# Selective scan: who takes a chunk's sums out of PSUM, and who adds the two directions

### Which function is being tuned?

```python
def _selective_scan(u, delta, A, Bm, Cm, Dv):
    def step(h, inps):
        u_t, dt, B_t, C_t = inps
        dA = jnp.exp(dt[:, :, None] * A)
        h = dA * h + (dt * u_t)[:, :, None] * B_t[:, None, :]
        y = jnp.einsum('bdn,bn->bd', h, C_t) + Dv * u_t
        return (h, y)
...
flat = xc.reshape(b, d, L)
flipped = xc[:, :, ::-1, ::-1].reshape(b, d, L)
xl = jnp.swapaxes(jnp.concatenate([flat, flat, flipped, flipped], axis=1), 1, 2)
...
y = _selective_scan(xl, delta, A, Bm, Cm, Dp)
...
yh = jnp.transpose(y1 + y2 + y3 + y4, (0, 2, 3, 1))
```

### Which lines change?

VectorE no longer touches the chunk's sums. ScalarE takes them out with copies (`keep_y`), placed in its program around the carries of the next chunk's first group. In the second sweep TensorE starts each bank with the first sweep's output, read from `YF` and multiplied by an identity that moves it to the other half of the partitions, written in reversed pixel order (`begin_y`); the bank then holds the sum of both sweeps, and ScalarE copies it back reversed. The first sweep's output is now stored with the partition halves changed back, as two copies of 64 partitions each. The first `add` of a bank always accumulates.

```diff
--- before.py
+++ after.py
@@ -963,7 +963,6 @@
 
                 PROJECT_AHEAD, DELTA_PE, TURN_PE = 6, (5, 8, 11), (13, 16, 19)
                 DELTA_DVE, DU_POOL = (8, 11, 15), (8, 11, 15)
-                Y_DVE = (1, 2)
                 TURN_B_PE = 4
 
                 def at(n):
@@ -1121,18 +1120,20 @@
 
                     def add(m, j):
                         z, g, half, k = at(m)
-                        first = z >= NSC and g == 0 and half == 0 and j == 0 and k != 1
                         last = g == NGN - 1 and half == 1 and j == GN - 1 and k > 0
                         for h in range(2):
                             ins = pe.matmul(PS[side(1 - h), Y_BANK[k], HT * half:HT * half + HT], w("ident", 64 * h, 64 * h + 64)[side(h), :],
-                                            H[side(h), m % GROUP, j, FIRST:FIRST + HT], start=first, stop=last)
+                                            H[side(h), m % GROUP, j, FIRST:FIRST + HT], start=False, stop=last)
                         return ins
 
-                    def times_d(z, k):
+                    def begin_y(z, k):
 
                         for h in range(2):
-                            pe.matmul(PS[side(1 - h), Y_BANK[k], 0:SW], DD[side(h), TILE_OF[k], :], pixels(U, z, k)[side(h), :],
-                                      start=True, stop=False)
+                            y = PS[side(1 - h), Y_BANK[k], 0:SW]
+                            if z < NSC:
+                                pe.matmul(y, DD[side(h), TILE_OF[k], :], pixels(U, z, k)[side(h), :], start=True, stop=False)
+                            else:
+                                pe.matmul(y[:, ::-1], w("ident", 64 * h, 64 * h + 64)[side(h), :], pixels(YF, z, k)[side(h), :], start=True, stop=False)
 
                     for i in range(4):
                         project(0, i)
@@ -1156,8 +1157,7 @@
                             pe.wait_ge(c_up, m + 1)
                             if gm == 0 and hm == 0 and km != 1:
                                 at_least(pe, y_kept, 2 * (zm - 1) + (Y_BANK[km] - Y_BANK[0]) + 1)
-                                if zm < NSC:
-                                    times_d(zm, km)
+                                begin_y(zm, km)
                         for pair in range(2):
                             if n < ALL:
                                 if SPLIT == 2:
@@ -1228,6 +1228,16 @@
                         if is_saved(g):
                             nc.scalar.activation(hc[:, g % NGN, :, :], H[:, KS:, :, SEG - 1], ACT.Copy).then_inc(saved, 1)
 
+                    def keep_y(z, b):
+
+                        act.wait_ge(summed, STEPS * z + STEPS - 1 + b)
+                        y, o = PS[0:128, Y_BANK[2 * b], 0:SW], pixels(YF, z, 2 * b)
+                        if z < NSC:
+                            nc.scalar.activation(o[side(0), :], y[side(1), :], ACT.Copy)
+                            nc.scalar.activation(o[side(1), :], y[side(0), :], ACT.Copy).then_inc(y_kept, 1)
+                        else:
+                            nc.scalar.activation(o, y[:, ::-1], ACT.Copy).then_inc(y_kept, 1)
+
                     def decays(g, k):
                         z = g // NGN
                         act.wait_ge(delta_up, KS * z + k + 1)
@@ -1265,6 +1275,8 @@
                             save(g - 1)
                         carry(g, 0)
                         carry(g, 1)
+                        if at_g == 0 and z > 0:
+                            keep_y(z - 1, 0)
                         if at_g == 0 and z + 1 < NSC:
                             keep(z + 1)
                         if z + 1 < 2 * NSC:
@@ -1277,6 +1289,8 @@
                                 softplus(q + 2)
                             if at_g == 3:
                                 keep_du(q + 2)
+                        if at_g == 0 and z > 0:
+                            keep_y(z - 1, 1)
                         carry(g, 2)
                         if g + 1 < GROUPS:
                             for k in range(KS):
@@ -1285,6 +1299,8 @@
                                     keep_du(KS * (z + 1) + 1)
                                 if k == 0 and at_g == 0 and z + 1 < NSC:
                                     keep_b(z + 1)
+                    for b in range(2):
+                        keep_y(2 * NSC - 1, b)
 
                 @block.gpsimd
                 def _(pool):
@@ -1341,14 +1357,6 @@
                         at_least(dve, du_up, q - 2 * KS + 1)
                         dve.scalar_tensor_tensor(out=DL[:, KS * (z % 2) + k, :], in0=PS[0:128, D_BANK[k], 0:SW], scalar=0.0,
                                                  in1=T1[:, q % 2, :], op0=ALU.max, op1=ALU.add).then_inc(delta_up, 1)
-
-                    def add_y(z, b):
-                        dve.wait_ge(summed, STEPS * z + STEPS - 1 + b)
-                        y, o = PS[0:128, Y_BANK[2 * b], 0:SW], pixels(YF, z, 2 * b)
-                        if z < NSC:
-                            dve.tensor_copy(o, y).then_inc(y_kept, 1)
-                        else:
-                            dve.tensor_tensor(o, y[:, ::-1], o, ALU.add).then_inc(y_kept, 1)
 
                     def scan_step(n):
                         g, half, k = n // GROUP, at(n)[2], at(n)[3]
@@ -1376,12 +1384,8 @@
                     for n in range(ALL):
                         scan_step(n)
                         z, st = divmod(n, STEPS)
-                        if z > 0 and st in Y_DVE:
-                            add_y(z - 1, Y_DVE.index(st))
                         if z + 1 < 2 * NSC and st in DELTA_DVE:
                             delta(KS * (z + 1) + DELTA_DVE.index(st))
-                    for b in range(2):
-                        add_y(2 * NSC - 1, b)
 
 
         def inverse_deviation(act, SQ, parts, eps, mm0):
```

### Where does the old version spend its time?

The page is one execution under the profiler, slowest core; times in us unless marked ns, Lnnn a source line. Parts: engine busy times, 40 slices in busy tenths (PEclk is TensorE's granted clock), DMA queues, the critical chain, the costliest instruction groups (busy, mean ns, idle before and its releaser), DMA issues. The chain is left out here.

```text
span 1358.7 us, 48460 instructions; the slowest of 8 cores (1341.3 to 1358.7 us)
## 1 busy us (share of the span) xinstructions
PE 1238.5 (91%) x20796; PEld 893.0 (66%) x20796; DVE 1079.6 (79%) x1582; ACT 817.1 (60%) x1980; POOL 795.0 (59%) x597
## 2 busy tenths in 40 slices
PE   6999999999788999999999888999898999999886
PEld 3366655544345878888878877888887887633442
DVE  8578856644394989999999899999999999727565
ACT  0567744447235757757767566677677676355474
POOL 5032233310203979889899898999999999600000
PEclk9989999989797999999999999999999999999886
DMA  7076000000106645646555545555555554100000
GB/s 196 0 180 155 3 1 1 1 1 0 36 24 142 145 111 136 142 113 154 123 137 124 134 121 136 139 136 142 132 141 128 142 143 108 38 0 1 1 0 18
DMA packets 27421, 121.76 MB, mean 90 GB/s; under 512 B 5748, under 2 KB 12516, under 8 KB 26776
## 3 DMA queue, kind: packets, MB, share of 16 engines
q1 hardware_dynamic: 27208, 118.66, 36.5%
HBM read 104.19 MB, written 13.65 MB: 87 GB/s over the span
## 5 line engine op out<-in xcount | busy, mean ns | idle before, releaser
L1371 DVE TENSOR_TENSOR_SCAN H<-A,PS 128x454 f32<-128x454 f32 x672 | 678.3, 1077 | 26.5 <-PE PS L1115 24.7
L1305 POOL TENSOR_TENSOR H<-H,CR 128x896 f32<-128x896 f32 x336 | 646.0, 1946 | 64.9 <-DVE H L1371 60.5
L1115 PE MATMUL PS<-DGB,DUT 56*64 56x112 f32 x10752 | 614.4, 260 | 41.6 <-issue 24.5
L1115 PEld LDWEIGHTS PS<-DGB,DUT 56*64 56x64 f32 x10752 | 548.8, 131 | 103.8 <-issue 89.3
L1127 PE MATMUL PS<-H,WP 64*64 64x224 f32 x5376 | 598.3, 363 | 9.6 <-issue 9.2
L1242 ACT ACTIVATE A<-DL,Aneg 128x448 f32<-128x448 f32 x672 | 384.3, 658 | 0.7 <-DVE H L1371 0.2
L1127 PEld LDWEIGHTS PS<-H,WP 64*64 64x64 f32 x5376 | 300.5, 132 | 14.1 <-issue 10.9
L1250 ACT ACTIVATE A<-H 128x4 f32<-128x4 f32 x168 | 33.7, 203 | 126.1 <-DVE H L1371 126.0
L679 DVE SCALAR_TENSOR_TENSOR LED<-Vp,WP,LED 96x448 f32<-96x448 f32 x91 | 68.5, 753 | 1.5
L574 PE MATMUL PS<-Vp,DG 96*96 96x448 f32 x154 | 66.7, 558 | 0.0
L1239 ACT ACTIVATE A<-hc 128x12 f32<-128x12 f32 x48 | 10.8, 226 | 86.7 <-DVE H L1371 61.8
(11 more groups left out here) (285 smaller groups left out, 1712.3 us busy)
## 6 DMA issues: line engine op xcount, KB each, us to landing
CR<-c_rows SPq DMA_DIRECT2D x112, 448.0 KB, 5.1
DGB<-b_diagonals SPq DMA_DIRECT2D x112, 392.0 KB
b_diagonals<-zeros SPq DMA_DIRECT2D x7, 1568.0 KB
M<-in_masks_dram SPq DMA_DIRECT2D x1, 1715.0 KB, 17.8
WP<-in_packed_dram SPq DMA_DIRECT2D x1, 1562.0 KB, 17.5
XPF<-in_x_dram SPq DMA_DIRECT2D x1, 1176.0 KB, 11.2
xg_save<-XG SPq DMA_DIRECT2D x1, 1176.0 KB, 6.3
XG_again<-xg_save SPq DMA_DIRECT2D x1, 1176.0 KB, 7.3
```

The lines of the kernel that those rows point to most:

```text
L1115: ins = pe.matmul(b_pair(n, pair, side(h))[:, :, FIRST + TB * i:FIRST + TB * i + TB], DUT[r, KS * (z % 2) + k, at_t, :], DG[r, n // GROUP ...
L1305: pool.tensor_tensor(h, h, CR[:, g % N_ROWS, :, HT * half:HT * half + HT], ALU.mult).then_inc(c_up, 1)
L1371: dve.tensor_tensor_scan(h[:, s], a[:, s], flat[:, base(n, pair):base(n, pair) + 2 * SEG], 0.0, ALU.mult, ALU.add).then_inc(scanned, 1)
```

### How fast was the old version?

| | before |
|---|---|
| time, median of 3 (all) | 1369.38 us (1364.91, 1369.38, 1392.62) |
| profiled execution, time / span of its slowest core | 1360.5 / 1358.7 us |
| spans of the eight cores | 1341.3 to 1358.7 us |
| busy over the span: TensorE, VectorE, ScalarE, GpSimd | 1238.5, 1079.6, 817.1, 795.0 us |
| scans on VectorE (672) | 678.3 us busy, first to last start 428.4 to 1173.6 us |
| products with C on GpSimd (336) | 646.0 us busy, mean 1946 ns |
| decays on ScalarE (672) | 384.3 us busy, mean 658 ns |
| carries on ScalarE (168) | 33.7 us busy, 126.1 us idle before them, nearly all for a scan |

### What was expected?

The prediction took VectorE to pace the scan, with GpSimd limiting the second sweep's gain. Its terms, 17 + 5 - 6 = 16 us saved, took 1369 us to about 1353 us, range 1341 to 1367.

### What happened to the run time?

The kernel now needs 0.52% less time.

| | before | changed |
|---|---|---|
| time, median of 6 | 1365.61 us (1362.41 to 1392.62) | 1358.63 us (1356.20 to 1360.44) |
| ratio to the kernel before, 95% interval | | 0.9948 [0.9927, 0.9969] |
| profiled execution, time / span of the slowest core | 1360.5 / 1358.7 us | 1356.7 / 1355.0 us |
| the scan, first to last scan operation, mean of the 8 cores | 744.6 us | 742.7 us |

The kernel is 7.0 us faster, 0.5%. It is a small gain that is clear of the noise, and less than half of the 16 us that were forecast. The interval stands for some 4 to 10 us. Now and then an execution of any kernel on the eight cores is slower by some per cent, as that of 1392.62 us here; ratios with an interval leave such executions out.

What follows compares the result with a forecast made beforehand.

Steps and rivals of the forecast that it cites:

- VectorE paces, and the 17.1 us in which it took the sums out of PSUM (28 drains) lie nearly all on the path: In the scan, TensorE at most two steps ahead: removing VectorE's 28 operations between scans saves nearly all their 17.1 us.
- VectorE busy for 51.50 of 51.50 us: Profile row for a late stretch of the second sweep, given in support of VectorE pacing the scan.
- 5 of the 18.6 us of waits ahead of the drains go: VectorE's waits before taking sums out: the next scan needs products less than a microsecond earlier, so only 5 us go.
- TensorE's 14 new starts of a bank, through an identity, cost 6 us: Second sweep: 14 more bank starts at 1.33 us each, 18.7 us in all, partly hidden by TensorE's lead; 6 us charged.
- 3 us of holes a chunk: VectorE's idle time in the first sweep, which has such bank starts; cited for charging 6 us for the new ones.
- GpSimd limits the second sweep to 1.1 us a chunk: GpSimd, busy 50.41 of 51.5 us, lets the second sweep shrink only 1.1 us per 51.5, 7 to 8 over seven chunks.
- ScalarE costs nothing: ScalarE's 28 half and 14 whole copies, some 25 us, fit its 15 us idle in 51.50; nothing charged.
- The strongest way to the other side: At chunk ends ScalarE waits for TensorE's last sums, delaying carry and decays: 3 us for each of 14 chunks, 1394 us.

### Why the prediction came out as it did

The measured time, 1358.6 us, lies in the range of 1341 to 1367 us and the direction was right, but the gain of 7.0 us is under half of the 16 us that the sum gave, and the range was so wide that a gain of nearly nothing would have lain in it too. The sum failed at what it took to pace the scan: it let VectorE pace, and TensorE's late instructions had no term in it.

**The main cause.** (A chunk has 24 scan steps, and a step usually takes 1.98 us.) TensorE's instruction packets arrive late behind the bursts of the B and C row loads, TensorE stands still until they are there, and these holes take back about half of what the change saves. With the row loads left out and every computing instruction kept, the kernel before took 1335.3 us and the changed one 1322.4: the change is worth 12.9 us, nearly twice the 7.0 us that it is worth with the loads. The holes of over 1 us on TensorE end 126 or 127 matmuls apart in its program, or a multiple of that, and 2.3 to 3.2 us after an instruction packet has started. They sum to 30.6 us in the scan of the kernel before and 36.6 us in the changed one, and to 0.3 and 0 us without the loads. The stretches at the lower clock of 1.2 GHz go with them, 6.6 and 12.8 us against 0.4 and 0.3 us. In the traces, the scan is shorter by 1.9 us with the loads and by 13.2 us without.

**Step: VectorE paces, and the 17.1 us in which it took the sums out of PSUM (28 drains) lie nearly all on the path.** Wrong in two ways. The size: without the loads a drain lengthened its step from 1.98 to 2.50 or 2.51 us, 0.53 us and not 0.61, so 28 of them are 14.8 us (two of the 28 came after the last scan). The place: with the loads, a chunk of the second sweep took 51.63 us with the drains and 51.80 us in the changed kernel, by one trace of each; with the drains moved to ScalarE and nothing added on TensorE it took 51.28, so 0.35 of the 1.05 us of two drains was kept. VectorE's work between two scans was largely time in which TensorE, late from a hole, caught up; that reading is argued from the traces and was not tried by itself. The row "VectorE busy for 51.50 of 51.50 us" was read as the bound, but it held for a stretch in which no hole happened to show; in the window from 747.5 to 799 us of the same core it was busy for 46.78 of 51.50 us, and such stretches counted as much.

**Step: 5 of the 18.6 us of waits ahead of the drains go.** They were read as the price of waiting for the end of a TensorE step. The amount was near: 4.7 us of them are five waits of 0.94 us in the first sweep, which stay when the row loads are left out, so they are the kernel's own. Another 3.2 us came after the last scan. The other 10.7 us went with the row loads, so they were TensorE's lateness from its holes. In the second sweep the first of the two steps with a drain took 3.51 us with the loads and 2.50 without. Such lateness does not go away with the instruction that waits: in the changed kernel it stands at step 20 (3.18 us, was 2.03) and in parts at 5 and 14.

**Step: TensorE's 14 new starts of a bank, through an identity, cost 6 us.** The busy time was near: 17.0 us, forecast 18.7. The cost was less by what was traced. Without the loads the second sweep's chunk takes 49.19 us with every step from 0 to 7 at 1.98 us: the identities are hidden altogether. With the loads, taking them out shortened a chunk from 51.80 to 51.28 us, 3.6 us over seven, by one trace of each. The 3 us of holes a chunk that were taken as a sign of the first sweep's starts stood in a window with a late instruction packet: a hole of 1.68 us ends in it. What the first sweep shows without loads had not been counted: once the drains are gone, TensorE's own start of the banks, its turning of B and its next delta come due while it has little lead, and steps 4 and 5 take 2.52 and 2.60 us (1.98 before). With the loads, and with the D terms left out, which are TensorE's own starts of the first sweep's banks, they took 2.22 and 2.21 us, so the starts have the larger part in it. Without the loads these two steps give back 1.2 of the 1.7 us that a first-sweep chunk wins at its steps 1 and 2.

**Step: GpSimd limits the second sweep to 1.1 us a chunk.** Not what limited it. With the loads the chunk did not shrink; without them it came to 49.19 us, below the 50.4 us that were read as GpSimd's floor. Those 50.41 us were its share of a window of 51.5 us and not what a chunk needs.

**Step: ScalarE costs nothing.** Right. Its 28 half copies and 14 whole ones took 22.6 us, forecast 25, and VectorE's waits for ScalarE went from 1.2 to 2.5 us (on the slowest core of each kernel). The strongest way to the other side, a late carry, did not come about.

### What carries over to other kernels?

A share of busy time near 100% in one stretch does not name the pacing engine where another engine ahead of it has holes elsewhere; tie both to the work (length of a step, of a chunk) before taking an engine's whole operation off the path. A wait that one instruction shows can belong to a late producer, and removing the instruction then moves it to the next consumer: here from the steps with the drains to steps 5, 14 and 20. In a kernel with long unrolled TensorE code and bulk transfers in bursts, count the "issue" holes and their distance in instructions first, and take differences of some us between single traces of two versions of it as no more than scatter until they come again.

### What did the runs show of the hardware?

- Instruction packets of 16.4 KB wait behind bulk transfers. With the row loads left out they start every 5.0 us, and TensorE of the core shown has no hole over 1 us in 141 of them; with 1680 KB of rows loaded per group (two transfers of 448 KB and two of 392 KB) it has 21 and 22 per core on average (kernel before and changed), up to 3.1 us each, and the changed kernel is 36.2 us slower (1358.6 against 1322.4, on different chips; the kernel before took 1365.6 on the one and 1363.6 on the other). That the bulk traffic delays the packets is shown by leaving the traffic out; by what order the queues are served was not tried.
- A hole can cost more than its length. After the one of 2.91 us shown above the clock was granted at 1.2 GHz for 3.4 us and a matmul of 0.36 us took 0.63. Stretches at that clock filled 12.8 us of the changed kernel's scan and 0.3 us without the loads.
- Where the late packets fall goes with the place of the instructions in the stream. The same TensorE instructions of the second sweep, with 112 fewer ahead of them, had their longest step at 19 instead of 2; with 128 more ahead in the changed kernel it went from 20 to 8. What that costs is not shown: chunks of 52.18 against 51.28 us in the first case, a scan longer by 2.9 us in the second, one trace of each kernel, and no clear verdict in the time.
